# Biases sent as one row, weight folds and masks on other engines, and twelve small reciprocal roots as powers on GpSimd

### What is the reference?

```python
x = x + 0.5 * L0_ffn(layernorm(x))         # x: (16, 512, 128); low-rank ffn folds to one 128x128 weight
x = x + L0_attn(layernorm(x))              # own layernorm inside; q, k of each head l2-normed; 2 steps
x = x + 0.5 * L0_ffn(layernorm(x))
x = x + 0.5 * L1_ffn(layernorm(x))         # gated experts: 1 shared + 8, top 2
x = x + L1_attn(layernorm(x))              # block mask from src_blocks, tgt_blocks
x = x + 0.5 * L1_ffn(layernorm(x))

def L0_ffn(x):  return x @ W.T + b + (x @ V_r) @ C.T
def layernorm(x):  return (x - mean(x)) / sqrt(var(x) + 1e-5)
def L0_attn(x):                            # 16 heads of 8
    h = (x - mean(x)) * rsqrt(var(x) + 1e-5) * ln_w + ln_b
    q, k, v = l2norm(h @ Wq + bq), l2norm(h @ Wk + bk), h @ Wv + bv
    state = q
    for _ in range(2):
        state = softmax(state @ k.T) @ v
    return x + state @ Wo + bo
```

### Which lines change?

The nine bias vectors are loaded as one row of 1152 numbers; TensorE spreads a row over the partitions by a product with a row of ones, and ScalarE copies it out. Before, each was loaded with a partition broadcast. The 20 weight loads become 14 in five groups; two of them (identity with the ffn weight, and the first q, k, v weight) are issued by ScalarE. Folded weights are copied back by ScalarE, all but the first; the factor 0.25 of w2 moves into the instruction that adds the expert output. Block mask and most zeroing become steps of GpSimd. The twelve layernorm roots are a power of -0.5 on GpSimd. In the first attention the high parts of the first four heads are made first. All priorities of the schedule are new.

```diff
-ZEROED = 14
+ZEROED_FIRST, ZEROED_REST = 7, 7
 PARTS = {
-    "fold": (("pe", 640), ("dve", 440)),
-    "masks": (("dve", 4410),),
+    "fold": (("pe", 350), ("dve", 520)),
+    "refold": (("pe", 640), ("act", 500)),
+    "spread": (("pe", 500), ("act", 700)),
+    "prep": (("act", 450),),
+    "zero": (("pool", 3700),),
+    "masks": (("pool", 6600),),
...
-    "ffn_aggr": (("dve", 2480),),
+    "ffn_aggr": (("dve", 300), ("pool", 1350)),
...
         loads = [
-            [(weff[:], ffn_wT), (vT, ffn_vT), (cT, ffn_cT), (id_sb[:], ident), (bffn[:], ffn_b.partition_broadcast(P))],
-            [(wqkv[0][:], wqkv0), (lnw_sb, lnw), (lnb_sb, lnb), (bqkv[0][:], bqkv0.partition_broadcast(P)),
-             (bo[0][:], bo0.partition_broadcast(P))],
-            [(con[:], consts), (wqkv[1][:], wqkv1), (wo[0][:], wo0), (wo[1][:], wo1), (gate_w[:], gateT),
-             (bqkv[1][:], bqkv1.partition_broadcast(P)), (bo[1][:], bo1.partition_broadcast(P)),
+            [(ident_weff[:], ident_w)],
+            [(vcT, ffn_vcT)],
+            [(wqkv[0][:], wqkv0)],
+            [(bias_sb, bias_rows), (con[:], consts)],
+            [(wqkv[1][:], wqkv1), (wo[0][:], wo0), (wo[1][:], wo1), (gate_w[:], gateT),
              (pairs_i[:, 0, :], src.partition_broadcast(P)), (pairs_i[:, 1, :], tgt.partition_broadcast(P)),
              (w13_flat, w13), (w2_sb[:], w2)],
         ]
...
+            def spread(n, i):
...
+                nc.tensor.matmul(bank[:, 0:cols.stop - cols.start], one_row, bias_sb[:, cols],
+                                 start=True, stop=True).then_inc(full_signal(key), 1)
...
         @block.scalar
         def _(act):
+            for i in (0, 2):
+                for dst, source in loads[i]:
+                    act.dma_start(dst, source).then_inc(loaded[i], 16)
...
+            def refold(n, i):
...
+                elif i == 3:
+                    ins = nc.scalar.activation(wqkv[0][:], bank[:, 0:3 * P], ACT.Copy)
...
         @block.vector
...
-                elif i == 4:
-                    dve.wait_ge(*have(2))
-                    scale = float(HD) ** -0.5
-                    nc.vector.tensor_scalar(bqkv[1][:, 0:P], bqkv[1][:, 0:P], scale, None, ALU.mult)
-                    nc.vector.tensor_scalar(w2_sb[:], w2_sb[:], 0.25, None, ALU.mult)
-                    nc.vector.tensor_scalar(wqkv[1][:, 0:P], wqkv[1][:, 0:P], scale, None, ALU.mult).then_inc(sem["prep"], 1)
...
-                norm_input(m_mv, m_st, m_n, sem["m_r"])
+                aggregate(m_mv, m_st).then_inc(sem["m_var"], 1)
...
+            def p0_first(n, b, i):
+
+                high_parts(i, 0, NG, sem["p0_first"])
...
         @block.gpsimd
...
+            def power(y, v):
+                return nc.gpsimd.tensor_tensor(y, v, minus_half[:].to_broadcast(list(y.shape)), ALU.pow)
+
+            def rsqrt(nt, mv):
+
+                link(nc.gpsimd.tensor_scalar(nt[:, 0, :], mv[:, :, 1], EPS, None, ALU.add))
+                return power(nt[:, 1, :], nt[:, 0, :])
...
+            def m_aggr(n, b, k):
+
+                pool.wait_ge(sem["m_var"], n + 1)
+                rsqrt(m_n, m_mv).then_inc(sem["m_r"], 1)
```

More of the change, by code:

```diff
@@ L56 @@
 WORK = {"st": 54, "sm": 54, "pv": 854, "ffn_y": 854, "o_y": 854, "m_logits": 60, "m_gu": 854, "m_down": 1920,
-        "p0_qkv": 640, "p1_qkv": 640, "m_gt": 40, "m_bc": 400, "fold": 500, "warm": 213}
+        "p0_qkv": 640, "p1_qkv": 640, "m_gt": 40, "m_bc": 400, "fold": 500, "refold": 500, "spread": 300, "warm": 213}
 MODE = {"st": "row", "sm": "row", "pv": "col"}
 PARTS = {
-    "fold": (("pe", 640), ("dve", 440)),
-    "masks": (("dve", 4410),),
[L64 to L67, removed]
+    "fold": (("pe", 350), ("dve", 520)),
[4 more added lines that the diff above has]
+    "masks": (("pool", 6600),),
+    "load": (("sp", 1600),),
+    "weights 0": (("sp", 500),),
+    "weights 1": (("sp", 100),),
+    "weights 2": (("sp", 900),),
+    "weights 3": (("sp", 500),),
+    "weights 4": (("sp", 7000),),
     "ffn_stats": (("dve", 900),),
-    "ffn_aggr": (("dve", 2480),),
+    "ffn_aggr": (("dve", 300), ("pool", 1350)),
     "ffn_xt": (("pe", 436), ("act", 480)),
@@ L81 @@
     "p0_norm": (("dve", 3460),),
-    "p0_hi": (("dve", 1140), ("pool", 600)),
-    "p0_low": (("pool", 1100),),
-    "p0_dup": (("act", 540),),
+    "p0_first": (("dve", 520), ("pool", 600)),
+    "p0_first_dup": (("act", 220),),
+    "p0_hi": (("dve", 950), ("pool", 1100)),
+    "p0_dup": (("act", 430),),
     "p0_op": (("pe", 436), ("act", 480)),
@@ L137 @@
[L137 to L141, removed]
@@ L198 @@
[L198 to L199 removed]
[6 rows of a table removed]
[L206 removed]
[9 rows of a table removed]
[L216 removed]
+    ('di', 0, 0): 19200, ('di', 0, 1): 34200, ('di', 0, 2): -9500, ('di', 0, 3): 5200, ('di', 1, 0): 61900,
@@ new lines @@
+    ('m_', 0, 1): -47500, ('m_', 1, 0): 15600, ('m_', 1, 1): 29800, ('m_aggr', 0, 0): -42000,
+    ('m_aggr', 0, 1): -40500, ('m_aggr', 1, 0): -200, ('m_aggr',): 7400, ('m_bc', 0, 1): -9500,
+    ('m_bc', 1, 0): 200, ('m_bc', 1, 1): 21800, ('m_bc',): -200, ('m_down', 0, 0): -14900,
+    ('m_down', 0, 1): -4100, ('m_down', 1, 0): -43100, ('m_down', 1, 1): -10700, ('m_down',): -7900,
+    ('m_gt', 0, 0): -10800, ('m_gt', 0, 1): 6700, ('m_gt', 1, 0): 65000, ('m_gt',): -10100,
+    ('m_gu', 0, 0): 53700, ('m_gu', 0, 1): -340200, ('m_gu', 1, 0): 47900, ('m_gu', 1, 1): 9200,
@@ L217 @@
+    ('st', 1, 3): -5100, ('st',): 1100, ('state', 0, 0): 12500, ('state', 0, 1): 1800, ('state', 0, 2): 20500,
+    ('state', 0, 3): 33000, ('state', 1, 0): 2400, ('state', 1, 1): 300, ('state', 1, 2): -1300,
[17 rows of a table added]
 }
 PLENTY = 0.6
-BANK = {**{n: n for n in "fold rows ffn_xt p0_xt p0_qkv p0_op turn o_t o_y m_xt m_logits m_gt m_bc p1_xt p1_qkv p1_op".split()},
+BANK = {**{n: n for n in "fold refold spread rows ffn_xt p0_xt p0_qkv p0_op turn o_t o_y m_xt m_logits m_gt m_bc p1_xt p1_qkv p1_op".split()},
@@ L476, in program @@
     t = Plan()
-    folds = []
     loads = []
-    for name, i in (("load", 0), ("weights", 0), ("weights", 1), ("load", 1), ("weights", 2)):
-        loads.append(t.step(name, i, after=[(x, "sp") for x in loads[-1:]]))
-    for i in range(10):
-        given = {0: ("weights", 0), 2: ("weights", 1), 4: ("weights", 2)}.get(i)
-        folds.append(t.step("fold", i, after=folds[-1:] + [given] + [(("p0_hi", 0, 1), "dve")] * (i == 4) + FIRST.get(i, [])))
-    masks = t.step("masks", after=[("fold", 4)])
+    for name, i in (("load", 0), ("weights", 0), ("weights", 1), ("weights", 3), ("weights", 2), ("load", 1), ("weights", 4)):
+        loads.append(t.step(name, i, after=loads[-1:]))
+    t.step("fold", 0, after=[("weights", 0), ("weights", 1)])
+    t.step("prep", after=[("weights", 2)])
+    t.step("refold", 1, after=[("fold", 0)])
+    t.step("spread", 0, after=[("weights", 3)])
+    t.step("refold", 2, after=[("weights", 2)])
+    t.step("refold", 3, after=[("refold", 2), ("prep",), ("fold", 0)])
+    t.step("spread", 1, after=[("weights", 4), ("p0_hi", 0, 1)])
+    for i in range(4, 10):
+        t.step("refold", i, after=[("weights", 4), ("p0_hi", 0, 1), ("refold", i - 1)])
+    zero = t.step("zero")
+    masks = t.step("masks", after=[("weights", 4), ("p0_hi", 0, 1)])
     last = None
@@ L492, in program @@
         t.step("ffn_xt", b, k, after=[x, ("weights", 0), (("p0_qkv", b - 1, TC - 1), "pe") if b and k == 0 else None])
-        t.step("ffn_bias", b, k, after=[(("ffn_xt", b, k), "pe"), ("ffn_aggr", b, k), ("fold", 1)])
-        t.step("ffn_y", b, k, after=[("ffn_xt", b, k), ("fold", 1)],
+        t.step("ffn_bias", b, k, after=[(("ffn_xt", b, k), "pe"), ("ffn_aggr", b, k), ("spread", 0)])
+        t.step("ffn_y", b, k, after=[("ffn_xt", b, k), ("refold", 1)],
                part_after=[("dve", ("ffn_bias", b, k)), ("dve", ("ffn_aggr", b, k))])
@@ L502, in program @@
         t.step("p0_stats", b, after=[x])
-        t.step("p0_aggr", b, after=[("p0_stats", b), ("fold", 3)])
+        t.step("p0_aggr", b, after=[("p0_stats", b)])
         t.step("p0_xt", b, after=[x])
@@ L506, in program @@
         for tc in range(TC):
-            t.step("p0_qkv", b, tc, after=[("p0_xt", b), ("fold", 3)] + before + [(("p0_qkv", b, tc - 1), "pe")] * (tc > 0),
+            t.step("p0_qkv", b, tc, after=[("p0_xt", b), ("refold", 3)] + before + [(("p0_qkv", b, tc - 1), "pe")] * (tc > 0),
                    part_after=[("dve", ("p0_aggr", b))])
@@ L513, in program @@
         for i in range(2):
-            t.step("p0_hi", b, i, after=[("p0_norm", b)] + [(("p0_hi", b, 0), "dve")] * i)
+            t.step("p0_first", b, i, after=[("p0_norm", b)] + [(("p0_first", b, 0), "dve")] * i)
+            t.step("p0_first_dup", b, i, after=[(("p0_first", b, i), "dve"), ("p0_first_dup", b, 0) if i else ("p0_first_dup", b - 1, 1) if b else None])
+        for i in range(2):
+            t.step("p0_hi", b, i, after=[(("p0_first", b, 1), "dve")] + [(("p0_hi", b, 0), "dve")] * i)
```

(183 more changed lines are left out.)

182 lines of the change are left out of this document (79 added, 103 removed), and 131 rows, old and new, of the table HURRY.

### Where does the old version spend its time?

One profiled execution on the slowest core, in us unless ns is written; L12 is line 12 of the kernel. 1 busy time (PEld: TensorE's weight loads), 2 busy tenths in 40 slices (PEclk: granted clock), 3 DMA queues, 4 the chain that ended last, 5 costly groups with the idle time before them and its releaser, 6 DMA issues.

```text
span 444.4 us, 7726 instructions; the slowest of 8 cores (436.7 to 444.4 us)
## 1 busy us (share of the span) xinstructions
PE 420.0 (95%) x2742; PEld 243.4 (55%) x2742; DVE 354.5 (80%) x950; ACT 282.2 (64%) x573; POOL 84.7 (19%) x94
## 2 busy tenths in 40 slices
PE   8779999999999999999998999999999989999996
PEld 8565333433334345577446967753634534558876
DVE  4598898999979889987737789889889999738581
ACT  1036997998799998655583134465987677862340
POOL 8051330000000011440121135002000022321440
PEclk9898998999999999999999599999999999999999
DMA  3810000000000000300001030000100004000500
GB/s 87 185 53 0 2 1 1 1 0 1 1 1 2 0 1 3 143 2 1 0 6 22 1 140 4 1 2 3 25 1 1 2 0 144 2 0 2 166 2 24
DMA packets 10789, 11.54 MB, mean 26 GB/s; under 512 B 5928, under 2 KB 9448, under 8 KB 10624
## 3 DMA queue, kind: packets, MB, share of 16 engines
q1 hardware_dynamic: 10752, 11.05, 8.6%
HBM read 9.88 MB, written 0.57 MB: 24 GB/s over the span
## 4 chain that ended last, share of the span: by engine, by line
PE 63%; DVE 24%; ACT 4%; DMA 3%; issue 3%; SPq 1%; POOL 1%; DVEq 0%; ACTq 0%
PE ps L1012 15%; PE ps L1089 10%; PE ps L1032 9%; PE ps L1100 7%; PE ps L881 7%; DVE shift L1499 6%; PE ps L994 6%; PE ps L875 3%; ACT probs L1160 3%; DMA bo<-in_bo 2%; PE ps L953 2%; DVE hid L1578 2%; DVE th L1571 2%; PE ps L888 1%; DMA G<-gates_dram 1%
## 5 line engine op out<-in xcount | busy, mean ns | idle before, releaser
L1160 ACT ACTIVATE probs<-ps 128x512 f32<-128x512 f32 x384 | 202.8, 614 | 45.6 <-PE ps L994 35.7
L1499 DVE TENSOR_REDUCE shift<-ps 128x1 f32<-128x512 f32 x256 | 161.8, 681 | 12.1 <-PE ps L1032 9.1
L1012 PE MATMUL ps<-probs,v 128*32 128x512 f32 x768 | 102.8, 611 | 1.5 <-ACT probs L1160 1.1
L994 PE MATMUL ps<-qT,kT 32*128 32x512 f32 x384 | 90.3, 497 | 1.1 <-DVE qT L1507 0.9
L1032 PE MATMUL ps<-kT,qT 32*128 32x512 f32 x256 | 75.2, 495 | 1.6 <-DVE shift L1499 0.6
L1089 PE MATMUL ps<-xe,w_sb 128*128 128x256 f32 x288 | 70.7, 393 | 1.5 <-POOL xe L1691 0.8
L1691 POOL TENSOR_TENSOR xe<-xT_m,G 128x512 f32<-128x512 f32 x36 | 45.6, 1272 | 137.4 <-issue 55.1
L1089 PEld LDWEIGHTS ps<-xe,w_sb 128*128 128x128 f32 x288 | 52.9, 194 | 15.4 <-issue 5.5
L994 PEld LDWEIGHTS ps<-qT,kT 32*128 32x128 f32 x384 | 36.6, 183 | 44.4 <-ACT probs L1160 23.5
L1032 PEld LDWEIGHTS ps<-kT,qT 32*128 32x128 f32 x256 | 29.6, 182 | 55.3 <-ACT probs L1160 21.2
L1232 ACT ACTIVATE th<-ps 128x256 f32<-128x256 f32 x72 | 27.8, 388 | 43.8 <-PE ps L1089 43.7
(11 more groups left out here) (172 smaller groups left out, 393.9 us busy)
## 6 DMA issues: line engine op xcount, KB each, us to landing
G<-gates_dram SPq DMA_DIRECT2D x8, 768.0 KB, 5.2
w_sb<-in_w SPq DMA_DIRECT2D x1, 1152.0 KB, 8.9
w_sb<-in_w SPq DMA_DIRECT2D x1, 576.0 KB, 11.4
v<-v_tok SPq DMA_DIRECT2D x32, 18.0 KB, 1.9
X<-in_x SPq DMA_DIRECT2D x2, 256.0 KB, 6.1
out<-X SPq DMA_DIRECT2D x2, 256.0 KB, 4.5
wqkv<-in_wqkv SPq DMA_DIRECT2D x2, 192.0 KB, 5.1
bqkv<-in_bqkv SPq DMA_DIRECT2D x2, 192.0 KB, 5.6
```

The costliest lines, as they stand in the source:

```text
L994: nc.tensor.matmul(bank, kT[b][rows, g * S + kc * P:g * S + (kc + 1) * P], qT[b][rows, g * S:(g + 1) * S], start=True, stop=True).then_inc ...
L1012: ins = nc.tensor.matmul(bank[ROWS * j:ROWS * (j + 1), :], v[:, at:at + ROWS], probs[:, n % QUADS, j, :], start=(kc == 0), stop=(kc == TC ...
L1160: nc.scalar.activation(probs[:, quad % QUADS, lane[key], :], side_bank(key), ACT.Exp).then_inc(sem["exp_done"], 1)
L1499: nc.vector.tensor_reduce(negative[:, tc, at:at + 1], side_bank(key), AX_X, ALU.max, negate=True).then_inc(sem["sm_read"], 1)
```

### How long did it take before?

| | |
|---|---|
| time, median of 3 runs | 444.09 us |
| the profiled execution's own time | 446.15 us |
| its span, slowest of 8 cores (others from 436.7) | 444.4 us |
| busy PE / DVE / ACT / POOL | 420.0 / 354.5 / 282.2 / 84.7 us |
| of PE's, blank tiles (L875) | 39.0 us |
| mean granted TensorE clock, core 0 | 0.973 |
| chain that ended last: PE / DVE / ACT / DMA / issue | 63 / 24 / 4 / 3 / 3 % |

### What was expected?

The prediction took the unoverlapped start, with its chain of waits through SyncE's serial loads, and afterwards a nearly always busy TensorE as the bounds: 444.1 - 9.5 (start) - 2.5 (VectorE relief) = 432 us, range 425 to 439.

### Faster or slower?

New time over old: 0.9535, so faster.

The changed kernel takes 423.71 us (median of 4 runs, 422.83 to 423.84) where the kernel before took 444.05 us on the same chip: a ratio of 0.9535, 95% interval 0.9515 to 0.9554, 20.3 us less. The forecast was 432 us in a range of 425 to 439, so the direction was right and the size was not. The 20 and 14 weight loads given with the change are 21 and 13, as its loads list shows.

A forecast was written before the change was run, and what follows sets the result against it.

The forecast's parts named there:

- the start: The first 37 us, which nothing overlaps: fewer loads, no bias broadcasts, no scalings and four heads first give about 9.5 us.
- the second term of the sum: VectorE after the start: relief mostly hidden behind busy TensorE, showing only where layernorms stand between stages; 2.5 us.
- The amount of work: Work taken off VectorE: some 20 us for all twelve roots, about 10 us more for folds and mask.
- The end of the first ffn sum: In the start: without the bias broadcast wait, the sum finishes at about 10.5 us, 5.5 us gained.
- The rest, with no scalings on VectorE and four heads ahead: Later in the start, at the fold of the second layer's weights, before the first scores: 4 us more.
- The way to the other side: ScalarE gets fold copies; powers over 2 us that wait on GpSimd cost each layernorm about 1 us: 447 us; slower 0.06.

### Why the gain was larger than predicted

**The main cause.** The work taken off VectorE is what made the stretch behind the start faster, above all the twelve layernorm roots. Moved alone, in the kernel before and in its old order, they took 7.5 us off. With nothing but the roots put back on VectorE, in the changed kernel's own order, the kernel took 454.0 us and not 423.7: 27.8 us more of VectorE's time cost 30.3 us. Of these, 28 us came behind the fifth layernorm's sums, where eight of the roots lie. With each power taken twice on GpSimd, so that those eight roots arrived about as late but VectorE did nothing more, the same stretch grew by only 5 us. So 5 us are the roots' later arrival and some 23 us the time in which VectorE could not make the row maxima that TensorE waits for, with the slower TensorE clock that came with it; TensorE's waits for row maxima rose from 0.7 to 10.8 us. In the kernel before, whose plan knew the slow roots, these waits came to only 1.9 us; its loss stood in other places, as the next part shows, and how much of it the plan's own gaps made up was not measured.

**The step that failed** is the second term of the sum: "TensorE is busy 52.5 of 54 us and 98.8 of 100 us, so work taken off VectorE is mostly hidden", priced at 2.5 us. It measured 12.6 us, the 20.3 us in all less 7.7 us of the start. The amount of work was well judged, about 30 us for 32.1 us measured; the overlap was not. The two shares were read between 46 and 200 us and carried over to the whole run. Up to the fifth layernorm's sums (159.58 us before, 149.80 us after) they told the truth: only 3.7 us of TensorE's 119.5 us of busy time since the first scores were blank tiles, and the change gained 2.1 us there. Behind them it gained 12.5 us of the span. There TensorE's busy time held 18.7 us of blank tiles (12.5 us after), 12.1 us of them between 200 and 300 us, where its share still reads 96.5 of 100 us; it stood another 12.4 us (10.1 us after), and 13 us on end, from 243.5 to 256.5 us, ran at the lower clock. Blank tiles fill a gap that the plan foresees, so a high busy share there did not say that TensorE was the limit. Over the whole run the chain of waits had 24% of its 444.4 us on VectorE, some 107 us, which the forecast did not use.

**The sum per engine.** The 12.6 us are not a sum of parts that each hold alone. The roots moved in the kernel before gave 7.5 us; the mask and six fold copies put back into the changed kernel cost 3.7 us. That leaves 1 to 2 us for the new order and the rest, and these figures come from different orders, so the split is rough and the share of the order stays open.

**The start** was forecast at 9.5 us and gave 7.7 us, first scores at 29.64 and not 37.33 us. The cause was right: the wait for the bias broadcast, until 14.24 us, is gone. The end of the first ffn sum was taken to be 10.5 us and came at 13.98 us, so that piece gave 2.7 us instead of 5.5. The sum waited 4.12 us for the ffn product, whose weight was folded the second time only at 10.44 us, behind three products for the biases on TensorE. The rest, with no scalings on VectorE and four heads ahead, gave 5 us instead of 4. That a microsecond of the start is one of the end is not shown: with the first scores held 3.1 us back the kernel took 1.9 us longer, uncertain by some 2 us.

**The way to the other side** did not come about. ScalarE was busy 51.1 of 54 us between 46 and 100 us and took its copies; a power took 1.03 us for four numbers a partition and 1.67 us for eight, under the 2 us that were feared, and it waited behind other work of GpSimd, the zeroing and the mask, only in the first 38 us (one root came 7.6 us behind its sums there). The eight roots behind 100 us came sooner than before, 11.6 us after their sums in all and not 20.0 us.

**The new order** was the strongest rival after the result, and the changed kernel with the old table of priorities took 452.4 us, which seemed to bear it out. But with both tables emptied the two kernels took 479.9 and 448.8 us, 31.1 us apart. So the gain is mostly in the work moved, as far as one order for each kernel can say. A table is worth 25 to 35 us to the kernel it was made for; the old one did the changed kernel no good, 452.4 against 448.8 us without any.

### What carries over to other kernels?

Before calling an engine the limit by its busy share, take out its filler work, do so in every stage of the run and not only in the two that were looked at, and read who has the rest of the chain of waits. Here a second engine with a quarter of the chain was worth relieving although the first read 98% in one stage. A short serial computation on an engine that works through its list in order holds up everything behind it, so try it on an idle engine even if it takes as long there. Judge an order and the work it orders together: undo a part in both orders, or take both orders away, before either gets the credit.

### What did the runs show of the hardware?

**A GpSimd addition holds up a short VectorE step.** The integer guess of the root takes 0.17 us in nine of twelve places of the kernel with the roots on VectorE, and 1.28 us where GpSimd's bias addition (1.27 us) starts 0.01 us ahead of it, at 247.18 and 247.19 us; another at 305.31 us took 1.29 us. In the kernel before it was 1.29 us twice, at 37.40 and 237.92 us. The Trainium skill, "SBUF — State Buffer", section "SBUF: two separate sides", says that GpSimd shares a pair of ports with those VectorE instructions that run in a two-port mode or read two inputs in SBUF (the latter only against a GpSimd instruction that reads SBUF), and that whoever starts first keeps it for a whole instruction while the other is blocked. The trace agrees in the timing: the short one ends with the long one, at 248.47 and 248.45 us. Which mode the guess ran in, no run shows.

**TensorE's clock gave back part of the time.** The windows of both kernels (engine columns, then the granted clock) from 0 to 20, 20 to 40 and 60 to 80 us, before:

```profile
0.00:20.00 20.00, 14.95 (x87) 13.23 (x88) 8.85 (x44) 2.48 (x3) 9.79 (x19) 0.91 0.55 108
20.00:40.00 20.00, 15.72 (x101) 12.66 (x100) 17.69 (x54) 7.11 (x18) 8.86 (x10) 0.91 0.18 73
60.00:80.00 20.00, 19.34 (x117) 7.91 (x118) 17.85 (x34) 16.89 (x35) 3.42 (x4) 0.91 0.00 1
```

and after:

```profile
0.00:20.00 20.00, 18.00 (x96) 14.50 (x96) 8.36 (x32) 5.81 (x14) 13.39 (x28) 1.00 0.53 151
20.00:40.00 20.00, 18.24 (x129) 11.85 (x129) 10.40 (x35) 14.04 (x33) 12.66 (x26) 1.00 0.01 2
60.00:80.00 20.00, 19.82 (x141) 7.95 (x133) 18.39 (x32) 18.00 (x38) 0.00 (x0) 1.00 0.01 2
```

In the first two stretches of before TensorE stood for 5.1 and 4.3 of 20 us, and in all three part of the time was granted at the lower level, 1.2 GHz; after the change, with 2.0 and 1.8 us of standing, the same stretches ran at 2.4 GHz throughout. The longest stretch at the lower level lay at about the same place in both, before and then after:

```profile
243.50:256.50 13.00, 12.58 (x49) 11.40 (x50) 8.45 (x47) 1.81 (x4) 1.96 (x4) 0.50 0.01 2
```

```profile
242.50:248.70 6.20, 6.20 (x21) 3.32 (x20) 4.76 (x22) 2.28 (x6) 2.01 (x4) 0.50 0.00 0
```

What the lower level costs shows in the kernel with the roots back on VectorE. The same product took 1061 ns on the mean between 311.8 and 321.0 us, at a granted clock of 0.50, and 605 ns between 322 and 332 us, at 1.00:

```profile
L1050 PE MATMUL ps<-probs,v 128*32 128x512 f32 x8 | 1.9, 1061 | 0.0
```

```profile
L1050 PE MATMUL ps<-probs,v 128*32 128x512 f32 x28 | 3.8, 605 | 0.0
```

So a microsecond at the lower level loses 0.43 to 0.5 us, an estimate from these two lines and the two levels. By the mean granted clock of the profiled executions, 0.973 before, 0.992 after and 0.957 with the roots back, some 24, 7 and 39 us ran at it. That puts 7 to 9 us of the 22.3 us between the spans before and after to the clock. Of the 30.0 us between the spans after and with the roots back it is 14 to 16 us, and there the same 2712 multiplications took 15.6 us longer and TensorE stood 14.4 us more. Part of this came with the roots: with them alone moved in the kernel before, the mean on the slowest core was 0.988 and not 0.973. Nor is it the whole of the gain: cores with a mean of 0.992 took 436.7 us in the kernel before (the median of 15 of them) and 421.5 us in the changed one (of 9).
